# A first stage in steps of 1024 pixels instead of 768, with all extremes ahead of all levels

### What is the reference?

```python
x = x + L0(_gn(x))
x = x + L1(_gn(x))          # projection, 4 sampled offsets per pixel, weighted sum

# inside L0, fuse = _gn(x)
a = jnp.abs(fuse[0])
mn = a.min(axis=(1, 2), keepdims=True)
ptp = a.max(axis=(1, 2), keepdims=True) - mn
q = jnp.floor(255.0 * (a - mn) / ptp)
f = jnp.fft.fftshift(jnp.fft.fft2(q), axes=(-2, -1))   # only some 4 x 4 frequencies of f are kept
fuse_Query = _conv1x1(FQ, Wq, bq)
...
fuse_Value = _conv1x1(fuse, Wv, bv)
return fuse_Value + fuse_Value * mask
```

### What was edited?

The steps grow from 768 to 1024 pixels (9 for each half instead of 12). All extremes of both halves come first, then the levels, halves alternating. The transposed levels of both halves stand side by side, and one matmul of 256 columns analyses both. The first half's normalisation runs in one go right behind its statistics, instead of between chunks of the second half's. Twelve chunks of values, not nine, come before the levels. The weights `wq` and `wp` are loaded at the start of the second stage, to make room.

```diff
-QCH = 768
+QCH = 1024
...
-                STEPS = [("extremes", 0, j) for j in range(NQ)]
-                BEHIND = 1
-                for j in range(NQ + BEHIND):
-                    STEPS += [("extremes", 1, j)] if j < NQ else []
-                    STEPS += [("levels", 0, j - BEHIND)] if j >= BEHIND else []
-                STEPS += [("levels", 1, j) for j in range(NQ)]
+                STEPS = [("extremes", t, j) for t in range(CB) for j in range(NQ)]
+                STEPS += [("levels", t, j) for j in range(NQ) for t in range(CB)]
...
-                IN_FIRST = 9
-                BESIDE = [2, 1] * (NQ // 2)
-                BESIDE += [int(i < CB * (NCH - IN_FIRST) - sum(BESIDE)) for i in range(NQ)]
+                IN_FIRST = 12
+                BESIDE = [1, 1, 1, 0] * 4 + [0, 0]
...
-                V_LAG = 3
+                V_LAG = 2
                 V_AFTER = {}
                 for c in range(IN_FIRST):
-                    V_AFTER.setdefault(min(6 + c, NQ + 2), []).append(c)
+                    V_AFTER.setdefault(5 + c + c // (IN_FIRST // 2), []).append(c)
...
-                        first_norm = normalise(0)
+                        for _ in normalise(0):
+                            pass
                         for j, _ in enumerate(chunk_stats(1)):
-                            if j in (0, 2, 5):
-                                next(first_norm)
+                            if j == 5:
+                                greatest(0, 0)
+                            if j == 11:
+                                least(0, 0)
...
                         scales(0)
-                        for kind, t, j in STEPS[NQ:]:
-                            if kind == "extremes":
-                                greatest(t, j)
-                                least(t, j)
-                                if j == NQ - 1:
-                                    scales(t)
-                            else:
-                                rounded(t * NQ + j)
-                                if t * NQ + j >= 1:
-                                    q_out(t * NQ + j - 1)
+                        for j in range(NQ):
+                            greatest(1, j)
+                            least(1, j)
+                        scales(1)
+                        for m in range(CB * NQ):
+                            rounded(m)
+                            if m >= 1:
+                                q_out(m - 1)
...
+                        pe.wait_ge(stats_done, CB * NCH - 5)
                         idle_turns(9)
                         group_sums(1)
...
-                        def analyse(n):
-
-                            t, j = n // NQ, n % NQ
-                            pe.wait_ge(qt_ready, n + 1)
+                        def analyse(j):
+
+                            pe.wait_ge(qt_ready, CB * (j + 1))
                             for k in range(QT):
                                 tile = j * QT + k
-                                m = T.matmul(ps[:, 6, t * P:(t + 1) * P], ana[:, tile * STACK:tile * STACK + P], qt_ring[n % 2][:, k, :],
-                                             start=tile == 0, stop=tile == NT - 1, skip_group_check=True)
-                            m.then_inc(qt_free, 1)
+                                last = T.matmul(ps[:, 6, 0:CB * P], ana[:, tile * STACK:tile * STACK + P],
+                                                qt_ring[j % 2][:, k, :, :].rearrange("p t c -> p (t c)"),
+                                                start=tile == 0, stop=tile == NT - 1, skip_group_check=True)
+                            last.then_inc(qt_free, 1)
...
-                        for n in range(CB * NQ):
-                            units = [(unit, kb) for unit in range(BEFORE[n], BEFORE[n + 1]) for kb in range(CB)]
+                        for m in range(CB * NQ):
+                            units = [(unit, kb) for unit in range(BEFORE[m], BEFORE[m + 1]) for kb in range(CB)]
                             for unit, kb in units[:FIRST_UNITS]:
                                 v_half(unit, kb)
-                            if n + 1 < CB * NQ:
-                                turn(n + 1)
+                            if m + 1 < CB * NQ:
+                                turn(m + 1)
                             for unit, kb in units[FIRST_UNITS:]:
                                 v_half(unit, kb)
-                            analyse(n)
+                            if m % CB == 0 and m > 0:
+                                analyse(m // CB - 1)
+                        analyse(NQ - 1)
...
                     @block.sync
                     def _(sp):
+                        sp.dma_start(wq[:, :, :], WqT.rearrange("(t p) n -> p t n", p=P)).then_inc(wq_landed, 16)
+                        sp.dma_start(wp[:, :, :], WpT.rearrange("(t p) n -> p t n", p=P)).then_inc(wp_landed, 16)
```

More of the change, by code:

```diff
@@ L169, in build @@
         small = sb("small", [P, 256])
-        wp = sb("wp", [P, CB, NPROJ])
         own_at = sb("own_at", [1, 1], U32)
@@ L214, in build @@
             mask = pick_mask[:, 3 * P // 2:(3 * P + CHUNK) // 2].bitcast(BF16)
-            wq = sb0("wq", [P, CB, C])
             bqs = sb0("bqs", [P, C], BF16)
@@ L247, in build @@
                 a_ring = [sb1(f"a_ring{i}", [P, QCH]) for i in range(RING)]
-                bq_parts = sb1("bq_parts", [3, 3 * P])
-                bq3 = sb1("bq3", [3, C])
+                qt_all = sb1("qt_all", [P, 2 * QT * CB * P], BF16)
+                early = qt_all[:, :].bitcast(F32)
+                bq_parts, bq3 = early[0:3, 0:3 * P], early[0:3, 3 * P:3 * P + C]
                 bq_rest, bq_sum, bq_row = (a_ring[RING - 1][0:3, i * C:(i + 1) * C] for i in range(3))
                 bqp = [bq_parts[:, i * P:(i + 1) * P].bitcast(BF16) for i in range(3)]
-                qt_ring = [sb1(f"qt_ring{i}", [P, QT, P], BF16) for i in range(2)]
+                qt_ring = [qt_all[:, i * QT * CB * P:(i + 1) * QT * CB * P].rearrange("p (k t c) -> p k t c", t=CB, c=P)
+                           for i in range(2)]
                 identh = sb1("identh", [P, P], F16)
@@ L305, in v_bank, with level @@
                     return n if n < UP_FRONT_V else 2 + (n - 2) % V_BANKS
-                STEPS = [("extremes", 0, j) for j in range(NQ)]
-                BEHIND = 1
-                for j in range(NQ + BEHIND):
-                    STEPS += [("extremes", 1, j)] if j < NQ else []
-                    STEPS += [("levels", 0, j - BEHIND)] if j >= BEHIND else []
-                STEPS += [("levels", 1, j) for j in range(NQ)]
-                NUMBER = {s: i for i, s in enumerate(STEPS)}
-                IN_FIRST = 9
-                BESIDE = [2, 1] * (NQ // 2)
-                BESIDE += [int(i < CB * (NCH - IN_FIRST) - sum(BESIDE)) for i in range(NQ)]
-                assert CB * IN_FIRST + sum(BESIDE) == CB * NCH
+                STEPS = [("extremes", t, j) for t in range(CB) for j in range(NQ)]
+                STEPS += [("levels", t, j) for j in range(NQ) for t in range(CB)]
+                NUMBER = {s: i for i, s in enumerate(STEPS)}
+                def level(m):
+                    return ("levels", m % CB, m // CB)
+                IN_FIRST = 12
+                BESIDE = [1, 1, 1, 0] * 4 + [0, 0]
+                BEFORE = [CB * IN_FIRST + sum(BESIDE[:m]) for m in range(CB * NQ + 1)]
+                assert BEFORE[-1] == CB * NCH
                 FIRST_UNITS = 2
-                BEFORE = [CB * IN_FIRST + sum(BESIDE[:n]) for n in range(CB * NQ + 1)]
-                V_LAG = 3
+                V_LAG = 2
                 V_AFTER = {}
                 for c in range(IN_FIRST):
-                    V_AFTER.setdefault(min(6 + c, NQ + 2), []).append(c)
+                    V_AFTER.setdefault(5 + c + c // (IN_FIRST // 2), []).append(c)
                 for c in range(IN_FIRST, NCH):
-                    step = next(n for n in range(CB * NQ) if BEFORE[n + 1] >= CB * (c + 1))
-                    n = min(step + V_LAG, CB * NQ - 1)
-                    V_AFTER.setdefault(NUMBER["levels", n // NQ, n % NQ], []).append(c)
+                    m = next(m for m in range(CB * NQ) if BEFORE[m + 1] >= CB * (c + 1))
+                    V_AFTER.setdefault(NUMBER[level(min(m + V_LAG, CB * NQ - 1))], []).append(c)
                 with nc.Block(no_gpsimd_drain=True) as block:
@@ L357, in _ @@
                         sp.dma_start(identb[:, :], k_["identb"].bitcast(BF16)).then_inc(late_landed, 16)
-                        sp.dma_start(wq[:, :, :], WqT.rearrange("(t p) n -> p t n", p=P)).then_inc(late_landed, 16)
-                        sp.dma_start(wp[:, :, :], WpT.rearrange("(t p) n -> p t n", p=P)).then_inc(late_landed, 16)
                         sp.dma_start(pick, k_["pick"].bitcast(BF16)).then_inc(late_landed, 16)
@@ L363, in _ @@
                         sp.dma_start(sel, k_["sel"]).then_inc(sel_landed, 16)
-                        sp.wait_ge(late_landed, 16 * 6)
+                        sp.wait_ge(late_landed, 16 * 4)
```

(56 more changed lines are left out.)

### What did one profiled run look like?

One profiled execution on the slowest core, in us unless ns is written; L12 is line 12 of the kernel. 1 busy time (PEld: TensorE's weight loads), 2 busy tenths in 40 slices (PEclk: granted clock), 3 DMA queues, 4 the chain that ended last, 5 costly groups with the idle time before them and its releaser, 6 DMA issues.

```text
span 328.2 us, 4821 instructions; the slowest of 8 cores (324.8 to 328.2 us)
## 1 busy us (share of the span) xinstructions
PE 273.4 (83%) x1594; PEld 208.8 (64%) x1594; DVE 257.2 (78%) x518; ACT 205.0 (62%) x366; POOL 147.3 (45%) x145
## 2 busy tenths in 40 slices
PE   0046988969997999999999999999679978688795
PEld 0012556847675665878888888788558656466684
DVE  2568999999998684577989899898976675576662
ACT  3442649798996856898898989893340743343310
POOL 6995335643442101114545546366514664555500
PEclk9996999989999999999999999999997799999999
DMA  6999495321220203210577776858793999999961
GB/s 191 289 301 313 145 285 115 94 67 36 63 66 0 51 0 71 50 48 24 155 221 235 219 232 203 219 179 285 248 351 90 261 323 321 305 296 295 304 232 32
DMA packets 35606, 59.23 MB, mean 180 GB/s; under 512 B 3355, under 2 KB 25662, under 8 KB 35454
## 3 DMA queue, kind: packets, MB, share of 16 engines
q1 hardware_dynamic: 26366, 32.84, 30.7%
q0 software_dynamic: 9216, 26.09, 29.2%
HBM read 38.66 MB, written 20.25 MB: 179 GB/s over the span
## 4 chain that ended last, share of the span: by engine, by line
PE 36%; DMA 17%; DVE 6%; issue 1%; ACT 1%; POOL 1%; DVEq 0%; ACTq 0%
PE ps L1330 19%; DMA xs<-table,index 10%; DMA v<-table,index 7%; PE ps L1311 5%; PE ps L1365 4%; DVE stats L1014 1%; PE ps L1423 1%; PE ps L1294 1%; PE ps L1447 1%; PE ps L1351 1%; DVE v L1007 1%; PE ps L1472 1%; PE ps L1297 1%; PE ps L1339 1%; POOL v L947 1%
## 5 line engine op out<-in xcount | busy, mean ns | idle before, releaser
L1330 PE MATMUL ps<-wq,s_ring 128*128 128x256 f32 x288 | 67.8, 380 | 0.1
L932 POOL TENSOR_TENSOR xs<-xs,v 128x512 f32<-128x512 f32 x34 | 43.8, 1305 | 46.3 <-DVE v L1007 46.1
L1330 PEld LDWEIGHTS ps<-wq,s_ring 128*128 128x128 f32 x288 | 54.0, 191 | 7.5 <-issue 0.9
L574 ACT ACTIVATE a_ring<-xs,small 128x768 f32<-128x768 f32 x48 | 47.3, 1025 | 6.6 <-DVE mns L420 2.2
L1264 ACT ACTIVATE stage<-ident,weights 128x128 f32<-128x128 f32 x63 | 19.4, 388 | 28.3 <-PE ps L1473 26.6
L381 DVE BATCH_NORM_STATS2 stats<-xs 128x6 f32<-128x512 f32 x36 | 22.3, 681 | 12.3 <-DMA xs<-in_x_dram 12.3
L971 DVE TENSOR_TENSOR s_ring<-sq_ring,ps 128x512 f32<-128x512 f32 x36 | 24.1, 682 | 7.9 <-ACT ps L1182 6.9
L643 PE MATMUL ps<-pick_mask 128*128 128x512 bf16 x37 | 12.9, 504 | 20.2 <-DMA group<-const_group 20.2
L1294 PE MATMUL ps<-ones 128*128 128x256 bf16 x181 | 27.3, 294 | 0.0
L979 DVE TENSOR_REDUCE row_max<-ps 128x16 f32<-128x512 f32 x36 | 24.6, 683 | 3.3 <-PE ps L1330 3.2
L581 ACT ACTIVATE v<-ps,small 128x512 f32<-128x512 f32 x36 | 22.7, 684 | 6.6 <-PE ps L636 6.6
(11 more groups left out here) (175 smaller groups left out, 614.1 us busy)
## 6 DMA issues: line engine op xcount, KB each, us to landing
table<-stage SPq DMA_DIRECT2D x72, 256.0 KB, 3.4
xs<-in_x_dram SPq DMA_DIRECT2D x11, 768.0 KB, 15.9
syn_ring<-const_syn POOLq DMA_DIRECT2D x18, 192.0 KB, 4.2
syn_ring<-in_x_dram POOLq DMA_DIRECT2D x8, 256.0 KB, 3.1
ana<-const_ana SPq DMA_DIRECT2D x1, 1736.0 KB, 7.2
high_ring<-in_x_dram POOLq DMA_DIRECT2D x6, 256.0 KB, 3.1
out_dram<-own SPq DMA_DIRECT2D x9, 128.0 KB, 8.6
xs<-in_x_dram SPq DMA_DIRECT2D x1, 512.0 KB, 19.6
```

The source lines that it names most:

```text
L574: S.activation(a_ring[i % RING][:, :], xs[:, t, j * QCH:(j + 1) * QCH], ACT.Abs, scale=column(scale)[:, t:t + 1], bias=column(bias)[:, t:t ...
L932: nc.gpsimd.tensor_tensor(xs[:, cb, here], xs[:, cb, here], v[:, cb, here], ALU.add) \
L1330: m = T.matmul(o, s2_ring[n % 2][kb][:, i * P:(i + 1) * P], wq[:, kb, :], start=False, stop=kb == CB - 1, skip_group_check=True)
```

### How long did it take before?

| | |
|---|---|
| time, median of 3 runs | 332.12 us (330.02 to 345.2) |
| time of the profiled execution | 330.02 us |
| its span, slowest core | 328.2 us (cores 324.8 to 328.2) |
| TensorE busy over the span | 273.4 us, 83% |
| VectorE busy | 257.2 us, 78% |
| ScalarE busy | 205.0 us, 62% |
| GpSimd busy | 147.3 us, 45% |

### Did it help?

The kernel now needs 3.0% more time.

The change makes the kernel slower: the ratio to the kernel before is 1.0298, with a 95% interval of 1.0265 to 1.0332, which is 9.8 us on 330. The median over all its runs is 346.69 us, that of before 330.03 in the same rounds; but in many runs the cores of one die or of both show a lower clock and take some per cent longer, so the ratios and all other times here are of runs without such cores, or, where a variant had none, of its named cores outside them. The profiled execution spans 340.3 us on its slowest core and 336.3 us in the mean of the eight, against 328.2 and 326.7 before.

A forecast was written before the change was run, and what follows sets the result against it. VectorE was taken to pace stage one until the scales, then TensorE the levels: 87 + 1 + 33 + 1.5 gives near 122.5 us against 122.2 before. Sum +0.3 us on 330 to 332, so 331.5 us, range 327.5 to 335.5.

The forecast's parts named there:

- the head: Start of stage one: normalisation done at once uses VectorE's 3.1 us gap, gaining 1 us; both halves normalised near 46 us.
- the extremes: Stage one's reductions: 36 of 1024 elements cost 40.7 us, some 1 us less than before; steps and scales end near 87 us.
- the levels: Stage one after all extremes: TensorE bounds them with 33 us of work, VectorE idles 10 us, last analysis ends near 122.5 us.
- waits on TensorE and ScalarE: In the first half's normalisation: the waits allowed for in estimating 1 us gained from VectorE's 3.1 us gap.
- The low clock at the start of the levels: TensorE waiting for the scales enters the levels at the lower clock; named only in the way to a slower end, 339 us.
- 33 us of TensorE work behind the scales: TensorE in the levels: eighteen turns 7.7 us, twelve units of values 17.9, nine wide analyses about 7.7.
- the strongest counter-case: Levels: lower clock and late copies stall TensorE, levels take 41 us rather than 34, time 339 us; slower overall given 0.05.
- The weights loaded late: Second stage: the weights are wanted only some 7 us into it, so their loading should hide.

### Why was the prediction wrong?

The main cause of the measured 9.8 us is that independent work which had filled the waits of TensorE and VectorE now stood behind those waits. Two losses on one path add up, both in stage one; the larger is TensorE's. TensorE did twelve instead of nine chunks of values ahead of the levels, but the levels came all behind the last scales, and with them twelve of the 36 units of values, where the kernel before has three behind that point. TensorE therefore idled 10.2 us ahead of the levels, with its next work behind a transposition that waited for them, and then set their pace. Moving three chunks (six units) and their copies into that gap, with nothing else changed, gave back 6.9 us of stage one. The normalisation in one go cost the rest: spreading it again gave back 3.8 us. With both, the kernel runs at 1.0011 (0.9981 to 1.004) of the time before. It was predicted at 331.5 us, within 327.5 to 335.5, with 5% on slower by over 2%; the runs behind the ratio lie at 338.9 to 342.2 us. On the slowest core the last analysis was predicted to end at 122.5 us and ended at 132.3: of these 9.8 us the head has 4.7, the extremes 1.0 and the levels 4.1.

- **The head: the step that failed first, and in sign.** The prediction let the first half's normalisation, done at once, use 3.1 us in which VectorE waited for x, and gain 1 us, so that both halves would be normalised and two steps done near 46 us. It was 50.7 us on the slowest core. The normalisation did start 2.5 us sooner (23.1 instead of 25.6 us) and ended at the same time, 33 us. One of its additions, of 128 x 1 numbers, took 3.27 us and ended with GpSimd's last long operation, at 29.7 us; then TensorE's sum and ScalarE's root follow. So the start did not move the end of the chain, and what had stood between its parts, chunks of statistics of 0.6 us each, was pushed behind it. The prediction had a term for waits on TensorE and ScalarE, and none for GpSimd or for the chunks.
- **The extremes: right, but for where they start.** Reductions of 1024 elements were put at 1.13 us start to start, and that is what they take (75.05 to 76.18 us in the trace). On the slowest core the last scales were done at 92.7 us, not 87; 4.7 us of that come from the head. The 1 us that larger steps should save shows as 1.6 us in the busy time (21.8 instead of 22.6 us for each of the two kinds of reduction).
- **The levels: the mechanism right, the size too small.** The prediction said that TensorE would set the pace with the values among them, 33 us of work, and that VectorE would idle 10 us. TensorE, once it had begun, waited 1.5 us for others there, and VectorE 13.0 (core 4). From the last scales to the last analysis it took 39.6 us on the slowest core, not 35.5. The low clock at the start of the levels, which the sum put at nothing, is 2.4 us of the missing 4.1: so much came back on the three cores on which filler matmuls kept the clock up. The rest is not parted; TensorE's one wait for VectorE near the end, 1.5 us, may be most of it.
- **Taking 33 us of TensorE work behind the scales as a fixed price was the mistake in method.** TensorE's idle gap ahead of the levels, 10 us, was named only in the strongest counter-case, for its clock, and that put the time at 339 us by levels of 41 instead of 34 us. The time came out there by luck: the levels took 4.1 us more than the sum had and not 7, and the head, which the counter-case did not have, makes up for it. A third of the values behind the gap was a choice of the change, priced by the prediction itself at 1.49 us a unit.
- **The weights loaded late** were said to hide, and did within 0.4 us: the mean span grew by 9.5 us and stage one by 9.2.
- **The order** by itself is not the cause; what it leaves TensorE to do behind the last scales is. With the earlier order put back and eight units of values behind the last scales, stage one still ended at 132.0 us; with seven units, at 126.8; with the new order kept and both repairs, at 121.8.

What stays open: why, in the repaired levels, VectorE still waits 4.4 us for TensorE's transpositions and 3.0 us for ScalarE's magnitudes, and which ring or bank binds there; and whether GpSimd's operations alone hold the end of the normalisation. No run took one of those away.

### What carries over to other kernels?

When work is reordered, count for each engine what independent work is left behind the last dependency (here the scales) and how long that engine idles ahead of it; both numbers stand in a timeline, and work that can move from the one to the other costs nothing there; three chunks moved here gave back 6.9 us. A chain of small operations across engines can be held up by one slow wait, so that an earlier start does not make it end earlier: put independent work between its parts rather than run it "at once". Before pricing a small VectorE operation at its usual 0.15 us, look at what GpSimd is doing then.

### What did the runs show of the hardware?

- VectorE additions and products of 128 x 1 numbers with both operands in SBUF took 1.0 to 3.3 us instead of 0.15 while GpSimd ran operations of 128 x 1536 with SBUF operands, and ended with them to within 0.03 us (29.71 and 29.69; 29.12 and 29.10; 29.17 and 29.15). A copy of one operand from PSUM, issued between two of them, ran in 0.16 us while GpSimd was busy.
- TensorE, idle for 10.2 us, came back at 1.2 GHz (granted clock 0.50) and stayed there for 4.3 us. With 36 filler matmuls ahead and an idle gap of 2.4 us left on every core, the clock stayed at 1.00 on three cores and fell to 0.50 on five: the same gap had both outcomes. Where it stayed up, the stretch behind was 2.4 us shorter; in the mean of eight cores stage one ended 1.4 us sooner.
